# First layer of a two-layer attention kernel: head loads, queues, orders, and a three-product maxima pass

**Profile.** How to read it: one execution, slowest core, us unless ns; L and a number is a source line. 1 busy time by engine, 2 the same in 40 slices (tenths; PEclk the granted TensorE clock), 3 DMA queues, 4 the chain that set the end, 5 groups by cost and what they waited for, 6 DMA issues and landing times. The chain is left out here.

```text
span 3431.3 us, 37334 instructions
## 1 busy us (share of the span) xinstructions
PE 2881.1 (84%) x11776; PEld 1998.5 (58%) x11776; DVE 1935.0 (56%) x2574; ACT 946.1 (28%) x1163; POOL 1068.5 (31%) x453
## 2 busy tenths in 40 slices
PE   6778977898778778877887788778878699999999
PEld 5544754474447445744564456446544488888887
DVE  5467356745663567356645663665366655555555
ACT  2233122213321332122223312331233233333333
POOL 0355045505540553055315521552156100000000
PEclk9888988998889888988998899889888899999999
DMA  5442643263336432633253435333633422222222
GB/s 175 135 83 53 175 115 83 71 178 88 82 84 178 100 83 77 184 77 83 81 178 77 83 90 178 73 78 105 175 82 63 133 83 83 83 83 81 79 75 74
DMA packets 276255, 354.92 MB, mean 103 GB/s; under 512 B 157712, under 2 KB 158352, under 8 KB 276112
## 3 DMA queue, kind: packets, MB, share of 16 engines
q1 hardware_dynamic: 276112, 353.02, 38.7%
HBM read 195.37 MB, written 117.44 MB: 91 GB/s over the span
## 5 line engine op out<-in xcount | busy, mean ns | idle before, releaser
L455 DVE TENSOR_REDUCE half_max<-ps 128x1 f32<-128x512 f32 x1024 | 659.6, 686 | 611.2 <-PE ps L579 596.9
L283 POOL TENSOR_TENSOR acc<-acc,pt 128x1024 f32<-128x1024 f32 x384 | 910.8, 2372 | 30.1
L316 ACT ACTIVATE pt<-ps 128x1024 f32<-128x1024 f32 x512 | 522.9, 1026 | 877.1 <-PE ps L595 877.1
L579 PE MATMUL ps<-k_st,q_hh 128*128 128x512 f32 x1024 | 432.4, 488 | 372.7 <-DMA k_hx<-k_hi_scratch 361.4
L283 POOL TENSOR_TENSOR acc<-pt 128x1024 f32<-128x1024 f32 x64 | 152.9, 2389 | 1558.1 <-ACT pt L316 1558.1
L579 PEld LDWEIGHTS ps<-k_st,q_hh 128*128 128x128 f32 x1024 | 224.3, 226 | 550.0 <-DMA k_hx<-k_hi_scratch 282.9
L594 PE MATMUL ps<-q_hh,k_st 128*128 128x512 f32 x1024 | 459.9, 449 | 30.2 <-DMA q_lx<-shift_t 25.9
L595 PE MATMUL ps<-q_lx,k_hx 65*128 65x512 f32 x1024 | 450.9, 440 | 0.0
L614 PE MATMUL ps<-pt,v_sb 128*64 128x512 f32 x2048 | 450.7, 592 | 0.0
L614 PEld LDWEIGHTS ps<-pt,v_sb 128*64 128x64 f32 x2048 | 146.4, 137 | 290.7 <-issue 272.5
L594 PEld LDWEIGHTS ps<-q_hh,k_st 128*128 128x128 f32 x1024 | 227.4, 222 | 97.6 <-issue 35.7
(11 more groups left out here) (110 smaller groups left out, 3723.5 us busy)
## 6 DMA issues: line engine op xcount, KB each, us to landing
q_hh<-q_hi_scratch SPq DMA_DIRECT2D x128, 256.0 KB, 3.8
xb<-x SPq DMA_DIRECT2D x36, 512.0 KB, 5.1
x_res<-x_scratch SPq DMA_DIRECT2D x66, 256.0 KB, 3.1
v_scratch<-pt SPq DMA_DIRECT2D x64, 256.0 KB, 2.6
q_hi_scratch<-pt SPq DMA_DIRECT2D x64, 256.0 KB, 2.1
q_lo_scratch<-pt SPq DMA_DIRECT2D x64, 256.0 KB, 2.4
k_hi_scratch<-pt SPq DMA_DIRECT2D x64, 256.0 KB, 2.5
k_lo_scratch<-pt SPq DMA_DIRECT2D x64, 256.0 KB, 2.9
```

Of the source, the lines that this page charges most:

```text
L283: nc.gpsimd.tensor_tensor(sums, pt[:, 0, :] if j == 1 else sums, pt[:, j, :], ALU.add).then_inc(acc_done, 1)
L316: nc.scalar.activation(pt[:, t, :], ps[:, bank:bank + 2, :].rearrange("p a n -> p (a n)"), ACT.Exp).then_inc(exp_done, 1)
L455: nc.vector.tensor_reduce(half_max[:, t, half:half + 1], ps[:, half, :], AX_X, ALU.max, negate=True).then_inc(max_done, 1)
L579: nc.tensor.matmul(ps[:, half, :], q_hh[:, e, t * P:(t + 1) * P], k_st[:, e, half * BANK:(half + 1) * BANK], start=True, stop=True).then_i ...
```

**Timings so far.**

| what | before |
|---|---|
| median of 3 runs | 3435.88 us |
| profiled execution, its own time | 3433.08 us |
| profiled execution, span | 3431.3 us |
| mean granted TensorE clock, share of full speed | 0.906 |
| PE (matmuls) busy | 2881.1 us, 84% of the span, 11,776 instructions |
| VectorE (DVE) busy | 1935.0 us, 56% |
| GpSimd (POOL) busy | 1068.5 us, 31% |
| ScalarE (ACT) busy | 946.1 us, 28% |
| DMA | 354.92 MB, 38.7% of 16 engines' span |

**Task.**

```python
def _L0_conv_ref(x, gn_scale, gn_bias, qkv_w, qkv_b, proj_w, proj_b):
    B, C, H, W = x.shape                      # 8, 512, 32, 32
    num_heads = 8
    head_dim = C // num_heads                 # 64
    N = H * W                                 # 1024
    h = group_norm(x, gn_scale, gn_bias)
    hf = h.reshape(B, C, N)
    qkv = jnp.einsum('oc,bcn->bon', qkv_w, hf) + qkv_b[None, :, None]
    q, k, v = jnp.split(qkv, 3, axis=1)
    ...
    attn = jnp.einsum('bhcn,bhcm->bhnm', q * scale, k)
    attn = jax.nn.softmax(attn, axis=-1)
    out = jnp.einsum('bhnm,bhcm->bhcn', attn, v)
    out = out.reshape(B, C, N)
    out = jnp.einsum('oc,bcn->bon', proj_w, out) + proj_b[None, :, None]
    return x + out.reshape(B, C, H, W)
```

**Modification.** The high and low scratch tensors of Q become one with the part as a dimension, and so do those of K; a head's operands come in four loads instead of six, plus a row of zeros that is copied into the 65th row of `q_lx`. The maxima pass adds a second matmul of 65 rows to each first one, and its halves alternate with those of the turned pass. The four small transfers that spread a head's maxima (`spread_shift`) are issued by ScalarE instead of SyncE, `move_out` uses two transfers instead of four. VectorE's last three parts of the norm chain come behind the output of head 6, and applying the norm behind the output of head 7; `sums_across` of head 6 moves into the middle of the last turned pass. The first four V items loop over the input tile outside, and TensorE waits for four projected tiles instead of one before the next batch item.

```diff
...
-    q_dram = [nc.dram_tensor(f"q_{p}_scratch", (C, N), F32, kind="Internal").ap() for p in ("hi", "lo")]
-    k_dram = [nc.dram_tensor(f"k_{p}_scratch", (C, N), F32, kind="Internal").ap() for p in ("hi", "lo")]
+
+    q_dram = nc.dram_tensor("q_scratch", (HEADS, 2, HD, N), F32, kind="Internal").ap()
+    k_dram = nc.dram_tensor("k_scratch", (HEADS, 2, HD, N), F32, kind="Internal").ap()
...
+        no_shift = k_hx[96:97, 0, :].bitcast(F32)
...
-                def load_head(head, loads):
-                    e, rows = head % 2, slice(head * HD, (head + 1) * HD)
-                    lo, hi = slice(0, HD), slice(HD, P)
-                    for n in loads:
-                        dst, src = ((q_hh[lo, e, :], q_dram[0]), (q_hh[hi, e, :], q_dram[0]),
-                                    (k_st[lo, e, :], k_dram[0]), (k_st[hi, e, :], k_dram[1]),
-                                    (q_lx[lo, e, :], q_dram[1]), (k_hx[lo, e, :], k_dram[0]))[n]
-                        sp.dma_start(dst.bitcast(F32), src[rows, :]).then_inc(qk_loaded[e], 16)
+                def load_head(head):
+                    e = head % 2
+                    sp.dma_start(k_st[:, e, :].bitcast(F32), k_dram[head].rearrange("p d n -> (p d) n")).then_inc(qk_loaded[e], 16)
+                    sp.dma_start(q_hh[:, e, :].bitcast(F32),
+                                 q_dram[head, 0:1].broadcast_to([2, HD, N])).then_inc(qk_loaded[e], 16)
+                    sp.dma_start(q_lx[0:HD, e, :].bitcast(F32), q_dram[head, 1]).then_inc(lx_loaded[e], 16)
+                    sp.dma_start(k_hx[0:HD, e, :].bitcast(F32), k_dram[head, 0]).then_inc(lx_loaded[e], 16)
+                    sp.dma_start(q_lx[HD:HD + 1, e, :].bitcast(F32), no_shift).then_inc(lx_loaded[e], 16)
 
                 def load_v(head):
                     sp.dma_start(v_sb[:, head % 2, :, :], v_dram[head].rearrange("(t p) d -> p t d", p=P)
                                  ).then_inc(v_loaded[head % 2], 16)
 
-                def spread_shift(b, head):
-                    sp.wait_ge(shift_ready, b * HEADS + head + 1)
-                    row = q_lx[HD:HD + 1, head % 2, :].bitcast(F32).rearrange("p (t q i) -> p t q i", q=4, i=32)
-                    for quad in range(4):
-                        sp.dma_start(row[:, :, quad, :], shift_t[quad * 32:quad * 32 + QT, :]).then_inc(shift_in[head % 2], 16)
-
                 def move_out(b, head):
                     sp.wait_ge(o_done, b * HEADS + head + 1)
                     pair, e = head // 2, head % 2
-                    for part in range(2):
-                        for c in range(2):
-                            dst = ho[part][e * HD:(e + 1) * HD, pair, c * BANK:(c + 1) * BANK]
-                            sp.dma_start(dst.bitcast(F32), o_stage[c * HD:(c + 1) * HD, part, :].bitcast(F32)).then_inc(o_moved, 16)
+                    for c in range(2):
+                        sp.dma_start(ho_parts[e * HD:(e + 1) * HD, :, pair, c * BANK:(c + 1) * BANK].bitcast(F32),
+                                     o_stage[c * HD:(c + 1) * HD, :, :].bitcast(F32)).then_inc(o_moved, 16)
...
-                            load_head(0, range(4))
+                            load_head(0)
                         if i == 5:
-                            load_head(0, range(4, 6))
                             for slot in range(2):
                                 sp.wait_ge(v_stored[slot], v_count)
                             load_v(0)
                             load_v(1)
                         if i == 8:
-                            load_head(1, range(3))
-                        if i == 9:
-                            load_head(1, range(3, 6))
-                        if i == QK_ITEMS - 2:
-                            spread_shift(b, 0)
...
-                        if h < HEADS - 1:
-                            spread_shift(b, h + 1)
                         if h < HEADS - 2:
                             sp.wait_ge(st_ready, b * HEADS * KT + (h + 1) * KT)
-                            load_head(h + 2, range(6))
+                            load_head(h + 2)
                         if h >= 1:
...
+                def spread_shift(b, head):
+                    act.wait_ge(shift_ready, b * HEADS + head + 1)
+                    row = q_lx[HD:HD + 1, head % 2, :].bitcast(F32).rearrange("p (t q i) -> p t q i", q=4, i=32)
+                    for quad in range(4):
+                        act.dma_start(row[:, :, quad, :], shift_t[quad * 32:quad * 32 + QT, :]).then_inc(shift_in[head % 2], 16)
...
+                        if i == QK_ITEMS - 1:
+                            spread_shift(b, 0)
                         qk_hi(b, i)
                     for h in range(HEADS):
                         for t in range(KT):
                             exp(b, h, t)
+                        if h < HEADS - 1:
+                            spread_shift(b, h + 1)
                         if h >= 1:
                             output_hi(b, h - 1)
                     output_hi(b, HEADS - 1)
...
-                def output(b, h):
+                def output(b, h, between=None):
                     dve.wait_ge(sum_ready, b * HEADS + h + 1)
                     nc.vector.reciprocal(r_bc[:], ps[:, sum_bank(h), :]).then_inc(inv_done, 1)
                     dve.wait_ge(inv_done, b * HEADS + h + 1)
                     o = ps[:, O_BANK + h % 2, :]
                     nc.vector.tensor_tensor(o, o, r_bc[:], ALU.mult).then_inc(o_scaled, 1)
+                    if between is not None:
+                        norm_stats(b + 1, *between)
                     dve.wait_ge(o_hi_done, b * HEADS + h + 1)
                     nc.vector.tensor_tensor(o_stage[:, 1, :], o, o_stage[:, 0, :].bitcast(F32), ALU.subtract).then_inc(o_done, 1)
 
...
-                            for part in range(5):
+                            for part in range(2):
                                 norm_chain(b_next, part)
-                            for k in range(KC):
-                                norm_apply(b_next, k)
-                        if h >= 1:
+                        if 2 <= h < 2 + KC:
+                            output(b, h - 1, (h - 2, 0))
+                            norm_stats(b_next, h - 2, 1)
+                        elif h >= 1:
                             output(b, h - 1)
-                        if 2 <= h < 2 + KC:
-                            for half in range(HALVES):
-                                norm_stats(b_next, h - 2, half)
+                    for part in range(2, 5):
+                        norm_chain(b_next, part)
                     output(b, HEADS - 1)
+                    for k in range(KC):
+                        norm_apply(b_next, k)
                     for k in range(KC - 1):
...
-                def scores(b, h, t):
+                def scores(b, h, t, half):
 
                     e = h % 2
-                    if t == 0:
-                        pe.wait_ge(qk_loaded[e], b * 4 * 96 + (h // 2 + 1) * 96)
+                    if t == 0 and half == 0:
+                        pe.wait_ge(qk_loaded[e], b * 4 * 32 + (h // 2 + 1) * 32)
+                        pe.wait_ge(lx_loaded[e], b * 4 * 48 + (h // 2 + 1) * 48)
                         if h >= 3:
                             pe.wait_ge(inv_done, b * HEADS + h - 2)
-                    for half in range(HALVES):
-                        if not (h == 0 and t == 0):
-                            pe.wait_ge(max_done, b * HEADS * 2 * QT + (h * QT + t) * 2 + half - 1)
-                        nc.tensor.matmul(ps[:, half, :], q_hh[:, e, t * P:(t + 1) * P], k_st[:, e, half * BANK:(half + 1) * BANK],
-                                         start=True, stop=True).then_inc(s_ready, 1)
-
-                def scores_turned(b, h, t):
+                    if not (h == 0 and t == 0):
+                        pe.wait_ge(max_done, b * HEADS * 2 * QT + (h * QT + t) * 2 + half - 1)
+                    nc.tensor.matmul(ps[:, half, :], q_hh[:, e, t * P:(t + 1) * P], k_st[:, e, half * BANK:(half + 1) * BANK],
+                                     start=True, stop=False)
+                    nc.tensor.matmul(ps[:, half, :], q_lx[0:HD + 1, e, t * P:(t + 1) * P],
+                                     k_hx[0:HD + 1, e, half * BANK:(half + 1) * BANK], start=False, stop=True).then_inc(s_ready, 1)
+
+                def scores_turned(b, h, t, half):
 
                     e = h % 2
-                    if t == 0:
+                    if t == 0 and half == 0:
                         pe.wait_ge(shift_in[e], b * 4 * 64 + (h // 2 + 1) * 64)
-                    if h == 0 and t < 2:
-                        pe.wait_ge(qk_lo_done, b * QK_ITEMS + (14, 16)[t])
-                    else:
-                        pe.wait_ge(exp_done, b * HEADS * KT + h * KT + t - 1)
-                    for half in range(HALVES):
-                        cols = slice(half * BANK, (half + 1) * BANK)
-                        out = ps[:, ST_BANK + 2 * (t % 2) + half, :]
```

(120 more changed lines are left out.)

**Forecast.** TensorE was taken to set the first layer's pace, stopped by the next head's loads. Added matmuls +240, load waits -280, clock -60 and reciprocal wait -50 gave -150 us, about 3285; predicted 3280 us, range 3200 to 3360.

**After the run.** Slower: a run takes 40.2% more time than it did.

The changed kernel takes 4816.69 us (median of 4 runs, 4814.19 to 4820.27) against 3436.78 us for the kernel before in the same session: a ratio of 1.4018, 95% interval 1.3993 to 1.4042. It is 40% slower. The forecast was 3280 us.

The account below looks back on a forecast made before the run.

Parts of the forecast that it names:

- the added matmuls: Maxima pass, first layer: 128 more matmuls per batch item, 1,024 in all, costing about 225 to 245 us on the path.
- The strongest case that the prediction made against itself: At head boundaries, loads are bound by bytes and the stop shrinks only 2 us: about 3515 us; slower had chance 0.09.
- The load waits: Head boundaries, first layer: TensorE's idle time before the maxima pass falls from 7 to about 2 us, giving back 280 us.
- The wait for the reciprocal before the projection: End of each batch item: TensorE's wait for VectorE, 75.2 us in all, mostly goes; 50 us counted as gained.
- The clock: First layer: part of the slower TensorE clock behind each load stop is given back, say 60 us.

**Why the prediction was wrong.**

The main cause of the measured 4817 us is the shape of two kinds of transfers. The change stores Q and K with a pattern that begins with 2 heads, and loads the doubled high part of Q from a pattern that begins with 2 copies; each ran on 2 of the 16 DMA engines (DMA share 0.13 where nothing else ran, 50 GB/s for the stores; the trace records 3 landings for each such transfer, and 16 once it is cut in two parts of 64 rows). Of the 1,380 us lost, 1,074 are idle time of TensorE in the first layer (483 to 1,557 us); the rest is for the added matmuls (1,024 at 0.233 us, 239 us) and a lower clock. With the stores of the changed kernel cut into one per head, and nothing else, it took 3943.86 us; with the load cut in two alone 4069.01 us; with both 3173.21 us, which is 1,643 us less than the change and 7.5% faster than the kernel before (ratio 0.925, 0.9224 to 0.9276). All other parts of the change stayed in that run.

Step by step:

- That the maxima pass (the first scores of the next head) waits for the next head's loads and that this is TensorE's largest stop in the first layer: right for the kernel before, where PE stood idle 7 us at a head boundary and 361 us in all.
- That the loads can go out about 4.6 us sooner once ScalarE issues the small transfers of the row maxima, which stood ahead of them on SyncE: right. In the changed kernel the first load was issued at the end of the turned pass.
- That they then all land about 10 us after the first issue, as before: this step failed. In the changed kernel it took 19.9 us (median over the heads); with both kinds of transfers cut it took 8.5 us. The step carried the landing time of six loads of 64 rows over to four loads of another shape. The bytes were the same (355 MB), the number of engines was not, and idle time at the boundary grew from 7 to between 11 and 12 us, and to 20.9 us at the first boundary of an item. The stores of Q and K, whose pattern changed in the same way, were in no term of the sum; the larger part of the loss lies where they run, 115 us of each item in the stage of V, Q and K against 59 us in the heads. The strongest case that the prediction made against itself, loads bound by bytes, left the engines out too and stopped at 3515 us.
- The added matmuls, forecast at 225 to 245 us: without them the kernel with both cuts took 3005.15 us instead of 3173.21, so they cost 168 us on the path. By themselves 1,024 matmuls at 0.233 us are 239 us, as forecast; without them TensorE stood idle 38 us more in the first layer (205 against 167 us) and ran at a lower clock there (0.952 against 0.974).
- The load waits, forecast to give back 280 us: with both kinds of transfers cut PE's idle time ahead of the maxima pass fell from 372.7 to 118.4 us, 254 us.
- The wait for the reciprocal before the projection, forecast to give back 50 us: all 75 us went, already in the changed kernel, and about 17 us came back as a longer wait for the next item's norm.
- The clock, forecast at 60 us: with both kinds of transfers cut the mean granted clock rose from 0.906 to 0.977. Its worth alone was not measured. An estimate from the two traces: TensorE's idle time in the first layer, up to its last turned scores, fell by 316 us (483 to 167) and that stretch by 252 us, so its matmuls took 64 us more, although 239 us of matmuls came on; the difference of about 175 us is put down to the clock, 0.883 before and 0.974 after in that stretch.

So the mechanism that was forecast is there once the transfers run on all engines, but the sum was short even then: 150 us were forecast and 255 measured (3427.82 to 3173.21), below the forecast range. By that estimate it is the clock that the sum had too small, 60 us for about 175. The name in the profile's waits misled: most of them named the copied row of zeros, 4 KB, which only lands last. With that row left out of the changed kernel the waits named the load before it and were as long (up to 51.6 us, against 51.8).

**What to carry to other kernels.**

When a transfer is reshaped or merged, look at the outermost dimension of both its patterns before its bytes: here a leading 2 turned 193 GB/s into 50. In these traces a DMA share that stood still at 0.13, while every compute engine waited, told that 2 of 16 engines carried it; a window that also holds other transfers or none gives a mean that tells nothing. The transfer named in the wait is only the one that landed last. Cutting a transfer in two, at the price of one more issue of about 0.6 us, was far cheaper here than one merged transfer.

**What the runs showed of the hardware that was not expected.**

- A matmul of 64 rows set between matmuls of 128 and of 65 rows slowed four such matmuls in a row (two of the maxima pass, two of the turned pass) from 0.93 to 1.33 us at full clock; over the whole kernel, with both kinds of transfers cut, it took 3714.88 us instead of 3173.21. With 65 rows, of which the last was a row of zeros, each of the four took 0.23 us, as the 128-row matmuls of Q and K do (0.227 us from start to start). The Trainium skill, "TensorEngine Tiling (Array Packing)", section "Tiling Modes", lists 64 rows as a tiling of its own and says under "Key Properties" that changing the tiling mode drains TensorE; the runs agree with that: the 64-row weights were loaded only when their own matmul started, and so were the 128-row weights behind it; those of 65 rows were loaded 0.24 us ahead, under the matmul before. No trace shows the drain itself.
- The pattern with 64 rows also went with a lower clock. In the changed kernel with its slow transfers and 64 rows, all 824 turns of four matmuls without a stop in them ran at a granted clock of 0.50 (1.2 GHz); with 65 rows and the same transfers 164 of 840 did, and 613 ran at 1.00 (2.4 GHz). At one place PE worked without a gap from 913 to 945 us, after about 9 us idle, and the clock stayed at 0.50 throughout. With both kinds of transfers cut the 64-row pattern ran at 1.00 in 663 of 840 turns and at 0.50 in 162, with 65 rows at 0.50 in 11. What decides between the two levels was not tried.
